# GpSimd's long weight unit split in two around the token combination, and the gathers moved to the end of the iteration

**Trace summary.** The page is one execution under the profiler, slowest core; times in us unless marked ns, Lnnn a source line. Parts: engine busy times, 40 slices in busy tenths (PEclk is TensorE's granted clock), DMA queues, the critical chain, the costliest instruction groups (busy, mean ns, idle before and its releaser), DMA issues.

```text
span 2812.3 us, 54265 instructions
## 1 busy us (share of the span) xinstructions
PE 2671.5 (95%) x19200; PEld 2452.3 (87%) x19200; DVE 2206.1 (78%) x3708; ACT 1225.1 (44%) x2409; POOL 1011.2 (36%) x1189
## 2 busy tenths in 40 slices
PE   5898998899889999999999999999999999999998
PEld 5787887788789999999999999999999999999998
DVE  6877887788578888888888888888888888756555
ACT  4444444454344444444444444444444444444443
POOL 3445534444344243434344343434334343300000
PEclk8999999999999999999999999999999999999999
DMA  3232322222676597668667766966786686657552
GB/s 116 68 103 84 100 92 92 94 80 94 235 294 244 211 343 257 253 235 344 231 230 297 303 231 220 368 254 221 270 317 244 231 318 263 237 212 280 191 195 80
DMA packets 197576, 599.87 MB, mean 213 GB/s; under 512 B 21224, under 2 KB 80488, under 8 KB 185200
## 3 DMA queue, kind: packets, MB, share of 16 engines
q1 hardware_dynamic: 162160, 496.89, 48.4%
q0 software_dynamic: 35328, 101.82, 9.7%
HBM read 417.83 MB, written 180.75 MB: 213 GB/s over the span
## 4 chain that ended last, share of the span: by engine, by line
PE 69%; DVE 17%; issue 5%; ACT 3%; POOL 3%; DMA 3%; SPq 0%; DVEq 0%; POOLq 0%; ACTq 0%
PE bank_a L890 22%; PE down L898 21%; PE bank_b L890 12%; PE bank_c L890 6%; PE proj L713 5%; DVE inter L1438 2%; DVE inter L1429 1%; ACT k_diagonal L1014 1%; DVE rope_in L1274 1%; DVE rope_sin L1275 1%; DVE lut_line L1225 1%; DMA out<-x 1%; DMA h_scratch<-h_out 1%; DVE inter_parts L1445 1%; DVE rope_sin L1272 1%
## 5 line engine op out<-in xcount | busy, mean ns | idle before, releaser
L890 PEld LDWEIGHTS bank_a<-h_in,gu_slot 128*128 128x128 f32 x6144 | 855.4, 190 | 75.1 <-ACT copy_p L1174 9.7
L890 PE MATMUL bank_a<-h_in,gu_slot 128*128 128x256 f32 x6144 | 898.6, 282 | 7.1 <-ACT copy_p L1174 6.8
L898 PE MATMUL down<-d_slot,inter_parts 128*128 128x512 f32 x3072 | 837.0, 394 | 2.0 <-DVE inter_parts L1445 2.0
L898 PEld LDWEIGHTS down<-d_slot,inter_parts 128*128 128x128 f32 x3072 | 528.3, 190 | 69.1 <-DVE inter_parts L1445 2.4
L890 PE MATMUL bank_b<-h_in,gu_slot 128*128 128x256 f32 x3072 | 456.3, 284 | 17.8 <-DVE up_val L1451 17.8
L594 POOL TENSOR_TENSOR lut_v<-lut_v,signed_scale 128x512 f32<-128x512 f32 x96 | 124.4, 1296 | 843.4 <-DVE lut_v L1241 843.3
L890 PEld LDWEIGHTS bank_b<-h_in,gu_slot 128*128 128x128 f32 x3072 | 404.5, 192 | 25.3 <-DVE up_val L1451 25.3
L1176 ACT ACTIVATE gate_val<-bank_a 128x256 f32<-128x256 f32 x256 | 98.1, 383 | 429.7 <-PE bank_a L890 429.7
L1425 DVE TENSOR_TENSOR up_val<-bank_b,copy_p 128x256 f32<-128x256 f32 x256 | 108.3, 423 | 206.4 <-PE bank_b L890 206.4
L1445 DVE TENSOR_TENSOR inter_parts<-inter,inter_parts 128x512 fp32r<-128x512 f32 x256 | 205.0, 801 | 33.3 <-ACT inter_parts L1142 33.3
L1438 DVE SCALAR_TENSOR_TENSOR inter<-inter,gate_val 128x512 f32<-128x512 f32 x256 | 206.2, 805 | 27.3 <-ACT inter L1138 27.2
(11 more groups left out here) (127 smaller groups left out, 3748.2 us busy)
## 6 DMA issues: line engine op xcount, KB each, us to landing
h_in<-h_scratch SPq DMA_DIRECT2D x64, 3584.0 KB, 12.9
acc<-out SPq DMA_DIRECT2D x64, 1024.0 KB, 5.4
out<-acc SPq DMA_DIRECT2D x64, 1024.0 KB, 4.3
gu_slot<-w_scratch SPq DMA_DIRECT2D x32, 1792.0 KB, 10.4
w_scratch<-w_parts POOLq DMA_DIRECT2D x96, 512.0 KB, 6.6
h_scratch<-h_out SPq DMA_DIRECT2D x32, 896.0 KB, 5.2
d_scratch<-w_parts POOLq DMA_DIRECT2D x32, 512.0 KB, 3.4
d_slot<-d_scratch SPq DMA_DIRECT2D x32, 512.0 KB, 15.3
```

The costliest lines, as they stand in the source:

```text
L890: ins = pe.matmul(bank[:, 0:HALF], lhsT, rhs, start=(start and n == 0), stop=(n == len(pairs) - 1), skip_group_check=True)
L898: ins = pe.matmul(down[tc][:].rearrange("p (k h) -> p k h", k=2), inter_parts[:, j % 2, u, tc * P:(tc + 1) * P], d_slot[j][:, :, v, :], st ...
```

**Timings so far.**

| what | value |
| --- | --- |
| time, median of 3 runs | 2811.7 us (2808.75 to 2812.53) |
| the profiled execution's own time | 2813.89 us |
| its span in the profile | 2812.3 us |
| TensorE busy | 2671.5 us, 95% |
| VectorE busy | 2206.1 us, 78% |
| ScalarE busy | 1225.1 us, 44% |
| GpSimd busy | 1011.2 us, 36% |
| chain that ended last, by engine | TensorE 69%, VectorE 17%, ScalarE 3%, GpSimd 3%, DMA 3%, issue 5% |
| granted TensorE clock, mean | 0.984 |

**Reference program.**

```python
x = x + attention(einsum('bct,bcd->bdt', x, cond_weights[cond_index]), Wq, bq, Wk, bk, Wv, bv, Wo, bo, Wr, br)
x = x + ffn(x @ W.T + ((x @ A[adapter].T) @ B[adapter].T) * scaling[adapter],
            gate_packed, gate_scales, up_packed, up_scales, down_packed, down_scales)
...
# ffn: weights are 4-bit codes with one scale for 32 channels
vals = NVFP4_LUT[idx].reshape(N, K // block, block) * scales[:, :, None]
gelu = tanh(0.7978845608028654 * (gate + 0.044715 * gate ** 3)) * gate * 0.5 + gate * 0.5
out = (gelu * up) @ Wd.T
```

**Patch.**

`store_unit` of a long unit ends after its first store. What is left, two combinations, two splits and two stores, becomes a function of its own, `store_rest`. In the iteration it is called after the first `spread` instead of before it. The two gathers of a later tile's mixing weights move from ahead of the first `spread` to the end of the iteration. Outside the token iterations `store_rest` follows `store_unit` directly.

```diff
                 if k % 2 == 0:
                     split_store(c, n0, s0 + 1, lut_v[:, GATE_ROW], w_parts[:, 0], w_scr[c, chunk, :, W_A11:W_A12 + 1])
                     return
-                a11, a12 = lut_v[:, GATE_ROW, 0], lut_v[:, GATE_ROW, 1]
-                a21, a22 = lut_v[:, UP_ROW, 0], lut_v[:, UP_ROW, 1]
                 s1, s2 = lut_v[:, THIRD_ROW, 0], lut_v[:, THIRD_ROW, 1]
-                combine(s0 + 1, s1, a21, a22, ALU.add)
-                combine(s0 + 2, s2, s1, a11, ALU.subtract)
+                combine(s0 + 1, s1, lut_v[:, UP_ROW, 0], lut_v[:, UP_ROW, 1], ALU.add)
+                combine(s0 + 2, s2, s1, lut_v[:, GATE_ROW, 0], ALU.subtract)
                 split_store(c, n0 + 1, s0 + 3, lut_v[:, THIRD_ROW], w_parts[:, 1], w_scr[c, chunk, :, W_S1:W_S2 + 1])
+
+            def store_rest(c, k):
+
+                if k < 3 or k % 2 == 0:
+                    return
+                s0 = c * WSTEPS + WSTEP[k]
+                chunk = k // 2 - 1
+                n0 = 2 + 4 * chunk
+                a11, a12, a21, s2 = lut_v[:, GATE_ROW, 0], lut_v[:, GATE_ROW, 1], lut_v[:, UP_ROW, 0], lut_v[:, THIRD_ROW, 1]
                 combine(s0 + 5, a21, a11, a21, ALU.subtract)
                 split_store(c, n0 + 2, s0 + 6, lut_v[:, UP_ROW], w_parts[:, 0], w_scr[c, chunk, :, W_S3:W_A22 + 1])
                 combine(s0 + 8, a12, a12, s2, ALU.subtract)
...
                 if t > 0:
                     store_unit(*UNITS[t - 1][-1])
-                if t + MIXES < NT:
-                    gather(t + MIXES)
                 if t > 0:
                     spread(t, t - 1, 0)
+                    store_rest(*UNITS[t - 1][-1])
                 scale_unit(*UNITS[t][0])
                 if t < NT - 1:
                     k_low(t + 1)
                 if len(UNITS[t]) > 1:
                     store_unit(*UNITS[t][0])
+                    store_rest(*UNITS[t][0])
                     scale_unit(*UNITS[t][1])
                 if t > 0:
                     spread(t, t - 1, 1)
                 if t < NT - 1:
                     q_low(t + 1)
+                if t + MIXES < NT:
+                    gather(t + MIXES)
```

More of the change, by code:

```diff
@@ L688, in _ @@
             store_unit(*UNITS[NT - 1][-1])
+            store_rest(*UNITS[NT - 1][-1])
             with pool.Fori(EARLY, NCP - 1) as c:
@@ L692, in _ @@
                     store_unit(c, k)
+                    store_rest(c, k)
             for k in range(6):
@@ L695, in _ @@
                 store_unit(NCP - 1, k)
+                store_rest(NCP - 1, k)
             for q in w_stored:
```

**After the run.** New time over old: 0.9973, so close to no change.

The full change took 2802.74 us in the median of 8 runs (2797.13 to 2805.61), the kernel before 2809.86 us (8 runs, 2806.61 to 2812.53). The ratio is 0.9973 with a 95% interval of 0.9962 to 0.9984: faster by 7.1 us. Timed again on another occasion it was 2802.69 us against 2811.27 us, ratio 0.9962 (0.9949 to 0.9976).

A forecast was written before the change was run, and what follows sets the result against it. It took ScalarE's wait for the token combination, behind GpSimd's in-order work, to lengthen five long token-stage iterations; feed-forward, bound by TensorE, stays. Four iterations' 18.4 us plus about 2 us make 20 us: 2792 us, between 2783 and 2804.

The forecast's parts named there:

- ScalarE's wait for the combination would go: Long token-stage iterations: the combination starts at about 423.0 instead of 433.62, so ScalarE's 5.99 us idle wait for it disappears.
- the later part of the unit, moved behind the combination, would hold up VectorE's eighth dequantisation step: Long iterations: later part ends at about 431.8, not 429.9; VectorE's last dequantisation step delayed about 3.1 us, some 4.6 us gained.
- the fifth, t = 14: Long iteration without gathers ahead of the combination: surplus smaller by about 2.6 us, gain about 2 us.
- the short iterations would gain nothing: Token iterations opening with a short weight unit: ScalarE hardly waited there, so no gain was counted.
- The way to slower: VectorE's rotation path sets the five long iterations, each 1.84 us longer: 9.2 us, 2821 us; chance of slower 0.05.

**Why the prediction was right in its sign and wrong in its size.**

The prediction was 2792 us, 20 us less than before, in a range of 2783 to 2804 us. Measured were 2802.74 us, 7.1 us less than the 2809.86 us of before. The direction held and the range holds the time; about a third of the expected gain came.

**The main cause of what was measured.** The gain comes from moving the two gathers to the end of the iteration: with the gathers moved alone and the weight unit whole, the kernel took 2802.12 us against 2810.42 us (0.9973, interval 0.9961 to 0.9985), as good as the full change. Only part of that is the token combination, which they no longer hold up. In the profile of that kernel the five long iterations (those that open with a long weight unit) were 3.6 us shorter together, and the others up to t = 13 were 5.2 us shorter. The split of the unit brings no gain that the times show: alone it took 2811.01 us against 2810.42 us (1.0005, 0.9996 to 1.0014). On top of the gathers the profiles have the long iterations 3.0 and 3.5 us shorter with it, which the intervals of the times neither show nor exclude. What it saves in one wait of ScalarE it gives back in another. With the gathers moved alone ScalarE waited 23.1 us for the combination and 21.0 us for the rotated keys in the token stage; with the split as well 0 and 49.1 us.

**That ScalarE's wait for the combination would go: right.** It fell from 29.5 us to none.

**That the later part of the unit, moved behind the combination, would hold up VectorE's eighth dequantisation step and the key rotation behind it: right as a mechanism, wrong in size.** This is the step of the prediction that failed. It said "about 3.1 us of delay stay, and some 4.6 us go" in each of four long iterations, and about 2 us in the fifth, t = 14, which has no gathers. As the sum had it, the gathers were to bring 4 x 2.6 = 10.4 us of the 20 and the split 5 x 2 = 10 us. The gathers brought 8.3 us when moved alone. The split brought nothing that the times show. In the profile the four long iterations that had gathers became 2.1 us shorter in the mean (197.06 to 188.82 us for the four), not 4.6 us, and the fifth 1.7 us longer, not 2 us shorter.

**Where the missing time went.** Three terms show in the rows of the full change. Times after the exponential are counted from ScalarE's first exponential of the iteration.

- The step became later than the sum had it. It was put at 16.92 + 1.84 = 18.76 us after the exponential; it came at 19.3 us in three of the five iterations and at 19.6 and 20.2 us in the others. In iteration t = 8, the one at 20.2 us, the token combination ahead of the later part took 2.15 us instead of 1.84 us, and the later part 7.05 us instead of 6.78 us (a subtraction took 2.13 us instead of 1.28 us, other operations and gaps less). GpSimd also began that iteration 2.28 us after the exponential instead of 1.44 us, behind the end of a store; why, no run shows.
- The key rotation behind the step became longer: 3.63 us in t = 8 instead of 2.80 us. One of its products took 1.52 us instead of 0.70 us, with GpSimd's scale multiplication, which follows the later part, now beside it. So ScalarE took up the rotated keys at 23.6 to 24.4 us, where a step at 18.76 us and the rotation of before give 22.2 us. In t = 8 that was 24.4 us, and in the kernel before, behind the wait for the combination, 23.6 us: the keys came no sooner. What was won is that TensorE did its output projection and half of its query products meanwhile.
- TensorE then had to wait for ScalarE at another place, ahead of its last 24 query matmuls. After about 3.0 us of idleness those took 4.53 and 5.49 us in the iterations t = 4 and 14 instead of 3.14 us. That is 1.4 and 2.35 us that the sum did not have. The kernel before had paid such a price too, at its wait for the combination: there 12 matmuls took 4.5 to 5.5 us in each of the five iterations, and 2.9 us with the full change.

The rows of the kernel before for iteration t = 8 (start us, us, operation):

```profile
414.44 2.74 POOL L657 TENSOR_TENSOR x<-x_in,bo 128x512 f32<-128x512 f32 x2 [10.82 <-DMA out<-x]
...
424.89 1.28 POOL L579 TENSOR_TENSOR w_parts<-lut_v,w_parts 128x512 fp32r<-128x512 f32 x1
...
429.07 0.74 POOL L579 TENSOR_TENSOR w_parts<-lut_v,w_parts 128x256 fp32r<-128x256 f32 x1
...
431.31 0.70 DVE L1274 TENSOR_TENSOR rope_in<-rope_in,cos 128x512 f32<-128x512 f32 x1
...
432.64 0.70 DVE L1277 TENSOR_TENSOR rope_in<-rope_in,rope_sin 128x512 f32<-128x512 f32 x1
...
436.58 0.62 ACT L1004 ACTIVATE k_whole<-rope_in 128x512 fp32r<-128x512 f32 x1
```

Added up, the three terms make 2.8, 2.2, 1.4 and 3.7 us in the iterations t = 4, 8, 10 and 14, and these iterations fell short of the forecast gain by 3.0, 2.4, 1.3 and 3.7 us. In t = 2 the terms make 1.6 of 3.5 us; the rest stays open.

This is an account from one profile; no run takes the three apart. With the full change, and VectorE's eighth step put behind the key rotation in the five long iterations, the kernel took 2796.58 us, 6 us less than the full change; the key rotation was then free of the later part, but ScalarE waited 10.7 us for the low part of the keys, which GpSimd makes after it. But the same exchange with the unit whole took 2793.12 us, 9 us less than with the gathers moved alone. So the exchange is worth something of its own, and its 6 us cannot be booked as what the split had lost in the step.

**That the short iterations would gain nothing: wrong.** With the gathers moved alone the iterations 0, 3 and 6 were 2.3, 0.5 and 0.6 us shorter and iteration 5 was 1.0 us longer. With the full change the iterations 0 to 13 that are not long ones were 5.4 us shorter together in one profile and 1.9 us in a second.

**The way to slower, that VectorE's key rotation and not ScalarE's wait sets the long iterations, at 1.84 us more each: this path became the one that ended last,** but it replaced ScalarE's wait instead of coming on top of it. In the iteration without gathers, t = 14, it did come out slower, by 1.7 us.

**What to carry to other kernels.**

When work is put behind something urgent in an in-order engine, follow also those who wait for the end of that work, and price the whole iteration by the path through them: here ScalarE's freed wait of 5.99 us came back two instructions later as one of 5.49 us. Add up the waits of the engine that is to be freed over all its releasers, before and after; one wait that falls to zero proves nothing. Of two moves made together, time each alone: the plain one, gathers that nobody waits for put where the engine idles anyway, had all the gain that the times show. The fastest kernel timed here left the unit whole, moved the gathers and put VectorE's dequantisation step behind the key rotation: 2793.12 us.

**What the runs showed of the hardware.**

TensorE's granted clock fell after short idle stretches, and what a wait cost was more than the wait. Stretches of the full change's iteration 14 (span, length, busy time and instructions of TensorE, its weight loads, VectorE, ScalarE and GpSimd; then granted clock, DMA share, GB/s):

```profile
694.00:696.80 2.80, 0.00 (x0) 0.00 (x0) 1.46 (x7) 2.73 (x6) 0.00 (x0) 0.84 0.47 142
696.80:702.40 5.60, 5.57 (x26) 5.57 (x27) 2.93 (x6) 0.86 (x3) 0.00 (x0) 0.50 0.01 3
702.40:708.00 5.60, 4.81 (x28) 4.11 (x26) 4.94 (x7) 3.02 (x5) 1.39 (x1) 0.97 0.00 0
```

TensorE stood still for 2.8 us, then ran its 24 matmuls at 0.50 of full speed, the 1.2 GHz level, and came back to the 2.4 GHz level after them. The same idle length did not always cost the same: in iteration 2 of the full change the same matmuls took 3.14 us after the same 2.97 us; with the gathers moved alone about 3.4 us of idleness was followed by 12 matmuls in 5.49 us four times and in 4.38 us once, and with VectorE's eighth step behind the rotation as well, 2.4 us was followed by 3.0 us twice and by 4.4 to 4.6 us three times; in the full change these 12 take 2.90 us. The Trainium skill, in "TensorE: Matmul & The Clock Gate", Part 1, says that the clock is gated by how busy the engine has lately been and has these two levels; the trace agrees.

VectorE and GpSimd slowed each other: in iteration 8 a 128x128 subtraction of GpSimd took 0.46 us in the kernel before, where VectorE stood idle, and 0.99 us with the gathers moved alone, where the key rotation ran beside it. A 128x512 sign step of VectorE took 0.67 us beside nothing but the issue of gathers (first row, kernel before), and 2.08 us beside GpSimd's combination (second row, full change):

```profile
380.95 0.67 DVE L1228 TENSOR_TENSOR signed_scale<-signed_scale,scales 128x512 int32<-128x512 int32 x1
414.44 2.08 DVE L1240 TENSOR_TENSOR signed_scale<-signed_scale,scales 128x512 int32<-128x512 int32 x1
```

The Trainium skill, in "SBUF — State Buffer", section "SBUF: two separate sides", says that the two share a pair of ports which one of them holds for a whole instruction while the other is blocked, also where a VectorE operation has two inputs in SBUF; the trace agrees as far as the durations go, and the blocking itself is not in it.
